# Row maxima of attention scores: one reduction over two PSUM banks in place of two over one bank each

## The diff under test

From head 1 on, a use covers a whole query tile: TensorE writes both halves of its scores to banks 3 and 4, and one reduction reads the 1,024 values of the pair and writes the maximum. So there are 8 such uses in slots 6, 8, ..., 20, and the transpose in slot 23, 9 in all. Before a use, TensorE waits until the reduction of the use before has ended, as both hold the same two banks; before, it waited for the last but one. The small reduction of the two halves' maxima (L1169) falls away from head 1 on. The first use of a head waits for both halves of the projected queries and keys at once. Head 0's 17 uses keep their three banks and their order.

```diff
-MUSES = 2 * TB + 1
+MUSES, WUSES = 2 * TB + 1, TB + 1
...
-        SLOTS = {6 + k: k for k in range(MUSES - 1)}
-        SLOTS[23] = MUSES - 1
+        SLOTS = {6 + 2 * k: k for k in range(TB)}
+        SLOTS[23] = WUSES - 1
+
+        def uses(h):
+
+            return MUSES + (h - 1) * WUSES if h else 0
...
 # TensorE
             def project(h, half, blocks=range(CB)):
 
                 out_bank = project_bank(h, half)
-                if h != 1:
-                    pe.wait_ge(m_free, h * MUSES + half + 1)
+                if h >= 2:
+                    pe.wait_ge(m_free, uses(h))
...
+            def m_products(h, i, half, MB):
 
                 s = h % 2
...
+                near = [j for j in (i - 1, i, i + 1) if 4 * half <= j < 4 * half + 4]
+                mm = pe.matmul(MB, QA[s][0:KROWS, i * P:(i + 1) * P], KA[s][0:KROWS, half * CH:(half + 1) * CH],
+                               start=True, stop=True)
+                for j in near:
+                    mm = pe.matmul(MB[:, (j % 4) * P:(j % 4 + 1) * P], DM[s][:, (i - j + 1) * P:(i - j + 2) * P],
+                                   rev, start=False, stop=True, skip_group_check=True)
+                return mm
+
+            def m_use(h, u):
+
+                pe.wait_ge(m_free, uses(h) + u)
+                if u < TB:
+                    if u == 0:
+                        pe.wait_ge(qk_hi, h * 2 + 2)
+                        pe.wait_ge(qk_lo, h * 2 + 2)
+                        for half in range(2 if h >= 2 else 0):
                             pe.wait_ge(qk_cp[half], 32 * (h - 1))
...
+                    for half in range(2):
+                        mm = m_products(h, u, half, bank(3 + half))
                     mm.then_inc(m_rdy, 1)
                 else:
                     pe.wait_ge(mx_rdy, h + 1)
-                    pe.transpose(MB[0:TB, 0:P], mx[:, :], ident).then_inc(m_rdy, 1)
+                    pe.transpose(bank(4)[0:TB, 0:P], mx[:, :], ident).then_inc(m_rdy, 1)
...
 # VectorE
+            def m_read(h, u):
+
+                if u < TB:
+                    dve.wait_ge(m_rdy, uses(h) + u + 1)
+                    if u == 0:
+                        dve.wait_ge(mx_rdy, h)
+                    ins = nc.vector.tensor_reduce(mx[:, u:u + 1], pair(3), AX.X, ALU.max)
+                    ins.then_inc(m_free, 1)
+                    if u == TB - 1:
+                        dve.wait_ge(m_free, uses(h) + TB)
+                        dve.sem_inc(mx_rdy, 1)
+                else:
                     dve.sem_inc(m_free, 1)
```

More of the change, by code:

```diff
@@ L321, in end_phase @@
             alone(eng)
-        SLOTS = {6 + k: k for k in range(MUSES - 1)}
-        SLOTS[23] = MUSES - 1
+        SLOTS = {6 + 2 * k: k for k in range(TB)}
+        SLOTS[23] = WUSES - 1
+        def uses(h):
+            return MUSES + (h - 1) * WUSES if h else 0
         EARLY = 9
-        def mbank(h, u):
-            return bank(3 + (h + u) % 2)
         def query_half(h, u):
@@ L337, in project_bank @@
         def project_bank(h, half):
-            return bank(7 - half) if h == 1 else bank(half) if h == 0 else mbank(h, half)
+            return bank(7 - half) if h == 1 else bank(half) if h == 0 else bank(3 + half)
         def first_mbank(u):
@@ L430, in load_head @@
                 if h >= 2:
-                    sp.wait_ge(m_rdy, (h - 1) * MUSES)
+                    sp.wait_ge(m_rdy, uses(h - 1))
                 for side in range(2):
@@ L583, in project, with m_first @@
                     mm.then_inc(pj_rdy, 1)
-            def m_use(h, u, first=False):
-                s = h % 2
[L588 to L603, removed]
+            def m_first(u):
+                MB = first_mbank(u)
+                if u >= 3:
+                    pe.wait_ge(m_free, u - 2)
+                if u < MUSES - 1:
+                    i, half = query_half(0, u)
+                    if u in (0, TB // 2):
+                        pe.wait_ge(qk_first, half + 1)
+                    if u == 0:
+                        pe.wait_ge(base_rdy, 1)
+                        pe.wait_ge(dm_ld[0], 32)
+                    m_products(0, i, half, MB).then_inc(m_rdy, 1)
+                else:
+                    pe.wait_ge(mx_rdy, 1)
+                    pe.transpose(MB[0:TB, 0:P], mx[:, :], ident).then_inc(m_rdy, 1)
@@ L604, in m_use @@
+            def m_use(h, u):
[5 more added lines that the diff above has]
+                        for half in range(2 if h >= 2 else 0):
                             pe.wait_ge(qk_cp[half], 32 * (h - 1))
-                    if u == 0:
                         pe.wait_ge(base_rdy, h + 1)
-                        pe.wait_ge(dm_ld[s], h // 2 * 32 + 32)
@@ L608, in m_use @@
[L608 to L613, removed]
+                        pe.wait_ge(dm_ld[h % 2], h // 2 * 32 + 32)
@@ L704, in head @@
                         if nxt is not None and last:
-                            m_use(nxt, MUSES - 1)
+                            m_use(nxt, WUSES - 1)
                         if nxt is None and 3 * j + q - EARLY < CB + TB:
@@ L716, in _ @@
             for u in range(MUSES):
-                m_use(0, u, True)
+                m_first(u)
                 for i, after in enumerate(FILL):
@@ L848, in max_row @@
             def max_row(h):
-                act.wait_ge(m_rdy, h * MUSES + MUSES)
+                act.wait_ge(m_rdy, uses(h + 1))
                 if h >= 3:
                     act.wait_ge(row_ld, 16 * (h - 2))
-                nc.scalar.activation(mrow[h % 2][:, :], mbank(h, MUSES - 1)[0:TB, 0:P], ACT.Copy, scale=-1.0).then_inc(mrow_cp, 1)
+                nc.scalar.activation(mrow[h % 2][:, :], bank(4)[0:TB, 0:P], ACT.Copy, scale=-1.0).then_inc(mrow_cp, 1)
             def w_head(k):
@@ L1092, in _ @@
             nc.vector.tensor_scalar(accg[:, 1, :], accr[:, :], stat[:, 1:2], None, ALU.mult).then_inc(mom_rdy, 1)
-            dve.sem_inc(m_free, 2)
             def finish_norm(which, meanwhile=lambda: None):
@@ L1155, in qk_rests, with m_first @@
                                                in1=KB[s][64:P, cols], op0=ALU.mult, op1=ALU.subtract).then_inc(qk_lo, 1)
[L1157 to L1163, removed]
+            def m_first(u):
+                MB = first_mbank(u)
+                dve.wait_ge(m_rdy, u + 1)
                 if u < MUSES - 1:
-                    i, half = query_half(h, u)
+                    i, half = query_half(0, u)
                     nc.vector.tensor_reduce(mxp[:, i, half:half + 1], MB, AX.X, ALU.max).then_inc(m_free, 1)
                     if u == MUSES - 2:
-                        dve.wait_ge(m_free, h * MUSES + u + 3)
+                        dve.wait_ge(m_free, MUSES - 1)
                         nc.vector.tensor_reduce(mx[:, :], mxp[:, :, :], AX.X, ALU.max).then_inc(mx_rdy, 1)
@@ L1172, in m_read @@
                         qs = slice(half * TB // 2, (half + 1) * TB // 2)
-                        nc.vector.tensor_tensor(QA[s][MROW:MROW + TB, half * CH:(half + 1) * CH].rearrange("p (a q) -> p a q", a=TB // 2),
+                        nc.vector.tensor_tensor(QA[0][MROW:MROW + TB, half * CH:(half + 1) * CH].rearrange("p (a q) -> p a q", a=TB // 2),
                                                 MB[0:TB, 0:P].unsqueeze(1).to_broadcast((TB, TB // 2, P)), mxmask[:, qs, :],
@@ L1176, in m_read @@
                     dve.wait_ge(row_rdy, 2)
+                    dve.sem_inc(m_free, 1)
+            def m_read(h, u):
+                if u < TB:
+                    dve.wait_ge(m_rdy, uses(h) + u + 1)
+                    if u == 0:
+                        dve.wait_ge(mx_rdy, h)
[4 more added lines that the diff above has]
+                        dve.sem_inc(mx_rdy, 1)
+                else:
                     dve.sem_inc(m_free, 1)
@@ L1251, in _ @@
                     qk_rests(0, 1)
-                m_read(0, u, True)
+                m_first(u)
             for h in range(NH):
```

## What the kernel has to compute

```python
# layer 0: attention with 8 heads, T = 1024 positions, 64 features a head
xi = jnp.einsum('bcft,hc->bhft', x, w_in)
xr = xi.reshape(B, h * f, T)
v = xr.reshape(B, h, f, T).transpose(0, 1, 3, 2)
qk = jnp.einsum('bct,dc->bdt', xr, w_qk)
...
sim = jnp.einsum('bhnd,bhmd->bhnm', q, k)
sim = (sim + bias) * scale            # bias by bucket of the relative position
attn = jax.nn.softmax(sim, axis=-1)   # needs a maximum for each query row
out = jnp.einsum('bhnm,bhmd->bhnd', attn, v)
...
# layer 1: gate with a threshold
gate = jax.nn.sigmoid(jnp.einsum('bcnd,ed->bcne', coeffs, W) + b)
gated = coeffs * gate
return jnp.where(jnp.abs(gated) < threshold, jnp.float32(0.0), gated)
```

## The kernel as it stood

| what | value |
|---|---|
| time before, median of 2 runs | 546.54 us (546.04 to 547.04) |
| profiled execution, its time | 545.53 us |
| its span, slowest core (core 0) | 543.6 us |
| spans of the cores | 543.6, 542.4, 542.3, 540.3, 543.3, 543.2, 530.4, 531.2 us |
| granted TensorE clock, mean of each core | 0.912 to 0.919 on cores 0 to 5, 0.966 and 0.963 on cores 6 and 7 |
| TensorE busy | 489.0 us (90%) |
| VectorE busy | 365.1 us (67%) |
| ScalarE busy | 310.3 us (57%) |
| chain that ended last | TensorE 75%, VectorE 14%, ScalarE 5%, DMA 3% |
| reductions L1166 (128x512) | 128 of 685 ns, 84.2 us busy |
| TensorE idle before L609 | 9.4 us, of it 7.9 us until a reduction L1166 ended |
| period of one head (from one reduction L1169 to the next) | 31.1 us at clock 0.81 (214.8 to 245.9 us), 28.5 us at clock 1.00 (245.9 to 274.4 us) |

### Profiler output for the unedited kernel

The page is one execution under the profiler, slowest core; times in us unless marked ns, Lnnn a source line. Parts: engine busy times, 40 slices in busy tenths (PEclk is TensorE's granted clock), DMA queues, the critical chain, the costliest instruction groups (busy, mean ns, idle before and its releaser), DMA issues.

```text
span 543.6 us, 8615 instructions; the slowest of 8 cores (530.4 to 543.6 us)
## 1 busy us (share of the span) xinstructions
PE 489.0 (90%) x3394; PEld 262.0 (48%) x3394; DVE 365.1 (67%) x537; ACT 310.3 (57%) x459; POOL 166.8 (31%) x123
## 2 busy tenths in 40 slices
PE   1799869799999999999898789489999999999996
PEld 0334344365556555555555468324444444444444
DVE  1687698887878877778888548896654444443324
ACT  3379669676657677667777584573433333333222
POOL 0000064150605224150606141033453444434222
PEclk9899988788888888889999799779999999999999
DMA  8999759902011010202010350000111111111111
GB/s 222 350 334 333 224 62 270 336 18 41 4 29 13 11 33 1 44 0 42 1 35 1 126 174 14 0 0 20 59 52 46 43 56 40 58 40 58 40 58 59
DMA packets 21880, 45.49 MB, mean 84 GB/s; under 512 B 8384, under 2 KB 10944, under 8 KB 20816
## 3 DMA queue, kind: packets, MB, share of 16 engines
q1 hardware_dynamic: 21840, 44.94, 27.8%
HBM read 34.93 MB, written 8.42 MB: 80 GB/s over the span
## 4 chain that ended last, share of the span: by engine, by line
PE 75%; DVE 14%; ACT 5%; DMA 3%; issue 2%; POOL 0%; SPq 0%; ACTq 0%; DVEq 0%
PE ps L768 31%; PE ps L580 8%; DVE area L1183 5%; PE ps L609 5%; PE ps L659 5%; PE ps L635 4%; PE ps L636 4%; PE ps L532 3%; PE ps L640 3%; ACT area L888 3%; PE ps L537 3%; PE ps L661 2%; PE ps L742 2%; DMA xT<-x 2%; DVE mxp L1166 2%
## 5 line engine op out<-in xcount | busy, mean ns | idle before, releaser
L768 PE MATMUL ps<-area,WH 128*128 128x512 f16 (+1 forms) x528 | 154.0, 375 | 0.0
L966 POOL TENSOR_TENSOR area<-area 128x1024 f16<-128x1024 f32 x24 | 51.3, 2138 | 162.1 <-ACT area L888 162.1
L768 PE MATMUL ps<-area,WL 128*128 128x512 f16 (+1 forms) x264 | 99.1, 375 | 0.0
L1166 DVE TENSOR_REDUCE mxp<-ps 128x1 f32<-128x512 f32 x128 | 84.2, 685 | 17.9 <-PE ps L612 14.9
L888 ACT ACTIVATE area<-area 128x1024 f16<-128x1024 f32 x64 | 67.7, 1058 | 39.0 <-PE ps L661 38.4
L878 ACT ACTIVATE area<-ps 128x512 f32<-128x512 f32 x128 | 72.5, 593 | 15.5 <-PE ps L640 11.5
L768 PEld LDWEIGHTS ps<-area,WH 128*128 128x128 f16 x528 | 51.9, 98 | 60.1 <-issue 1.1
L1183 DVE TENSOR_TENSOR area<-area 128x1024 f16<-128x1024 f32 x40 | 58.0, 1452 | 17.2 <-ACT area L888 16.6
L659 PE MATMUL ps<-area 128*128 128x129 f16 x512 | 63.1, 230 | 3.8 <-DVE area L1183 2.1
L1017 POOL TENSOR_TENSOR yT<-xrT,xT 128x512 f32<-128x512 f32 (+1 forms) x32 | 40.1, 1252 | 82.1 <-DVE xrT L1328 82.1
L609 PE MATMUL ps<-area 112*128 112x512 f16 x128 | 52.8, 420 | 9.4 <-DVE mxp L1166 7.9
(11 more groups left out here) (159 smaller groups left out, 720.1 us busy)
## 6 DMA issues: line engine op xcount, KB each, us to landing
xT<-x SPq DMA_DIRECT2D x16, 1024.0 KB, 14.7
xT<-x_own SPq DMA_DIRECT2D x8, 1024.0 KB, 16.9
out<-yT SPq DMA_DIRECT2D x31, 256.0 KB, 2.7
xT<-W SPq DMA_DIRECT2D x2, 2048.0 KB, 19.4
WL<-w_qk SPq DMA_DIRECT2D x1, 1792.0 KB, 20.9
area<-bias_vectors SPq DMA_DIRECT2D x16, 96.0 KB, 4.0
area<-area SPq DMA_DIRECT2D x24, 64.0 KB, 2.1
area<-bias_vectors SPq DMA_DIRECT2D x16, 48.0 KB, 4.4
```

The source lines that it names most:

```text
L768: mm = pe.matmul(bank(n % 4)[:, 0:z - a], wp[:, k, e * P:(e + 1) * P], gp[s][:, k, a:z], start=(k == 0 and l == 0), stop=(k == TB - 1 and ...
L966: nc.gpsimd.tensor_tensor(Plo[j % 2], P32[j % 2], Phi[j % 2], ALU.subtract).then_inc(lo_pool, 1)
L1166: nc.vector.tensor_reduce(mxp[:, i, half:half + 1], MB, AX.X, ALU.max).then_inc(m_free, 1)
```

## On the chip

The kernel now needs 1.6% more time.

The changed kernel takes 555.57 us (median of 11 runs, 553.60 to 556.07), the kernel before 546.46 us (median of 10 runs, 545.73 to 547.04). The ratio is 1.0163, with a 95% interval of 1.0146 to 1.0181: slower by 1.6%. The profiled execution took 556.08 us, its span is 554.2 us.

What follows compares the result with a forecast made beforehand. The prediction took TensorE as the limit at clock 0.81 and a loop through ScalarE and VectorE at full clock; 4 x 1.3 + 3 x 2.0 = 11.2 us added gave 558 us, range 548 to 564 us.

Steps and rivals of the forecast that it cites:

- the band to which the forecast gave 0.45: Whole kernel: a time within 2% of the kernel before, chance 0.45.
- the likeliest outcome it named: Whole kernel: slower by over 2%, chance 0.52.
- VectorE's saving: VectorE in a head: 16 reductions become 8 of about 1.22 us, saving some 0.7 us of an engine with slack.
- The three stalls: Slots 8, 12 and 18: TensorE waits for 1.22 us of reduction in place of 0.65 us, 1.7 us a head together.
- the early products: Slot 8: four half uses in place of three stand ahead of its closing product, delaying the loop about 0.3 us.
- those 2.0 us: Each of three fast heads, at full clock: growth of about 2.0 us from the stalls and the additional half use.
- TensorE's own queue was to hide part of the delay: Heads at clock 0.81: the queue hides some of the 2.0 us, leaving 1.3 us a head.
- TensorE is the limit at this clock: Heads at clock 0.81: TensorE is busy 30.2 of 31.1 us, so the slow clock makes it the limit.
- one of the slow heads: The seven heads that prepare maxima for the next: four slow ones were counted at 1.3 us each.
- The way to the other side: Heads at clock 0.81: TensorE, waiting more, gets full clock; 31.1 us becomes 30.5 us a head, the whole 550 us.

## Review

### Why the prediction was right in its direction and range, and where its steps missed

**The main cause.** The forecast was 558 us in a range of 548 to 564 us; 555.57 us were measured, against 546.46 us before. That is 1.6% slower, in the band to which the forecast gave 0.45; the likeliest outcome it named, slower by over 2%, did not come. The kernel is slower because TensorE, with a single pair of banks for the scores of the maxima, has to sit out a whole reduction of 1.22 us where it had waited for one of 0.65 us, at places where that reduction stands behind other VectorE work. This is shown directly: with every product, slot and wait of the change kept and only the reduction cut to 0.69 us, a head of the later six takes 28.44 us in place of 29.51 us at clock 1.00 (28.48 us before the change) and 31.25 us in place of 32.32 us at clock 0.81 (31.25 us before), and the whole 549.17 us. If the grouping of the products two by two cost the time whatever the reduction's length, those heads would have stayed at 29.51 and 32.32 us. With the grouping kept and a reduction for each bank put back, so that the first bank is free after one of them, the head takes 29.03 us.

**VectorE's saving was worth nothing, as said.** VectorE's busy time fell by 12.7 us (365.1 to 352.4 us), about half of it by fewer reductions and half by shorter rests, and no head got shorter.

**The three stalls and the early products: right at clock 1.00, where about 2.0 us of delay were foreseen.** Three stalls of 0.57 us and 0.3 us for products that stand ahead of the loop make 2.0 us. Laid on the kernel before at the output's last addition, the changed kernel's delay grows by 0.75, 0.86 and 0.51 us in a head at clock 1.00, 2.12 us together. With the short reduction 0.51 us of it is left, so some 1.6 us belong to the longer reduction, where the three stalls were put at 1.7 us.

**The step that failed is that a head at clock 1.00 would grow by those 2.0 us; it grew by 1.03 us.** The forecast took the rest of the probabilities (the VectorE operation that subtracts their float16 head from the float32 values) as a fixed length. It isn't: where it starts while a GpSimd operation of the same loop runs, it ends 1.08 us after that one, however early it started. In the kernel before, the two rests that count took 1.60 and 2.24 us, in the changed kernel, which reaches them later, 1.23 and 1.52 us, so 1.09 of 2.12 us were given back. With the GpSimd operation behind the second of these left out of both kernels, the second rest takes 1.22 us in both, and the change costs 1.73 us a head in place of 1.03 us. The Trainium skill has a rule for this under "SBUF — State Buffer", section "SBUF: two separate sides": a VectorE operation with two SBUF inputs and a GpSimd operation that reads SBUF take a shared port pair as an exclusive lock, and the second one waits until the first is through. This case's traces agree with that rule: five overlaps in three kernels end 1.08 to 1.10 us after GpSimd's end, where the rest alone takes 1.23 us.

**At clock 0.81 the sum came near by luck.** There 1.3 us a head were foreseen, because TensorE's own queue was to hide part of the delay; 1.07 us were measured. But nothing was hidden: in such a head the delay grows by 0.80, 0.93 and 0.53 us, 2.26 us together, a little more than at clock 1.00. It is the rests again, 1.23 and 1.40 us in place of 1.47 and 2.35 us, that give 1.19 us back. That TensorE is the limit at this clock, the step on which the term rests, does not hold either: with one GpSimd operation left out, a head of the kernel before fell from 31.25 to 30.24 us although TensorE was busy 97% of it.

**Head 0 was counted as one of the slow heads, at 1.3 us, and lost 2.4 us or more.** From its own maxima to the first output it takes 36.4 in place of 34.0 us at clock 1.00, and 39.4 or more in place of 36.9 us at clock 0.81. In the kernel before, both rests were short in this head, 1.23 us each, so there was nothing to give back; the second one started 0.1 us ahead of GpSimd's operation. In the changed kernel it comes second and takes 1.51 us (clock 1.00) or 1.40 us (clock 0.81). Take that off, and head 0 lost 2.1 us at clock 1.00 and 2.3 us at clock 0.81, the same delay as in the later heads. With that GpSimd operation left out of both kernels, head 0 takes 36.12 in place of 34.00 us at clock 1.00, 2.12 us more. TensorE's idle time of up to 2.49 us ahead of the first products for the maxima looked like the cause, and wasn't: with the two halves of a head's first tile started apart again, so that this idle time fell to 0.47 us, head 0 still took 39.2 us and the kernel 556.33 us, because VectorE's order held back the first reduction anyway.

**The sum came out near for opposite misses.** The later six heads cost 6.2 us on the slowest profiled core, where 3 x 1.3 + 3 x 2.0 = 9.9 us were foreseen, and head 0 cost 3.8 us in place of 1.3 us, 1.3 us of it by a stretch at half clock that came late on that core.

**The way to the other side did not open.** It was that TensorE, idler than before, would be granted the full clock. In a head at clock 0.81 it is busy 30.44 of 32.31 us, 94%, in place of 97%, and the clock was 0.81 all the same. Over all executions listed core by core, 26 of 96 cores of the changed kernel had a mean clock of 0.96 or more, and 68 of 168 of the kernel before.

```profile
171.67:203.98 32.31, 30.44 (x245) 17.78 (x243) 22.38 (x25) 20.92 (x33) 10.12 (x7) 0.81 0.11 19
```

### What to carry to other kernels

When two small buffers are merged into one large one, count the time from the last product to the release of the buffer: a saved instruction on an engine with slack is worth nothing, and the longer hold is paid wherever that engine has other work ahead of the release. Before a delay is multiplied by the number of stalls, look at what else runs at those moments: an operation that waited for another engine's absorbed half of the delay here, and in head 0, where it had not waited before, it began to. A term that comes out near the measured number is no proof of its reason. And an idle time goes only where nothing stands right behind it: try the next wait in the trace before you blame the first.

### What the runs showed of the hardware that was not expected

**Who comes second waits, in both directions.** In head 0 of the kernel before (core 6), VectorE's rest started 0.11 us ahead and kept its 1.23 us, and GpSimd's subtraction took 2.40 us. In head 0 of the changed kernel (core 2), GpSimd started first and kept its usual 1.42 us, and the rest took 1.51 us:

```profile
112.53 1.23 DVE L1183 TENSOR_TENSOR area<-area 128x1024 f16<-128x1024 f32 x1
112.64 2.40 POOL L954 TENSOR_TENSOR area<-xrT,area 128x512 f16<-128x512 f32 x1 [0.18 <-POOL area L951]
```

```profile
113.86 1.42 POOL L967 TENSOR_TENSOR area<-xrT,area 128x512 f16<-128x512 f32 x1 [0.18 <-POOL area L964]
...
114.85 1.51 DVE L1206 TENSOR_TENSOR area<-area 128x1024 f16<-128x1024 f32 x1 [0.27 <-ACT area L901]
```

Earlier in head 0 of the changed kernel, on core 0, GpSimd's own rest of the probabilities, usually 2.13 us, started 0.10 us behind VectorE's and took 3.11 us.

The reductions from PSUM, one input and no SBUF, ran beside GpSimd at full speed: 1.19 us at 266.45 us, under an operation of GpSimd (L979) of 2.13 us from 266.37 us on.

**Merging two reductions saves little when they run back to back.** One reduction over 1,024 values took 1.22 us, one over 512 alone 0.69 us, but four of the small ones in a row took 2.60 us, 0.65 us each, so the merged one saves only some 0.08 us of 1.30 us. The Trainium skill, "VectorE: DVE Perf Modes", section "The TRN2 errata — SBUF-src ops pay a fixed extra latency per instruction", has a measured fixed term of about 150 cycles at 0.96 GHz for operations in SBUF, and 120 cycles in its table for those that read PSUM. Carried over to these reductions, one element a cycle, an estimate with 150 cycles is 1.22 and 0.69 us, as the trace has for single ones; with 120 cycles it is 1.19 and 0.66 us.

**A short stretch at half clock costs by where it falls.** In head 0 the granted clock was 0.50, TensorE's lower level of 1.2 GHz, for about 3 us on cores of both kernels. In the changed kernel this stretch lay at about 99 to 102 us on core 1, and at about 105 to 108 us on core 0, where TensorE had just stood idle from 102 to 104 us. Busy time in one microsecond of it (length, then TensorE, its weight loads, VectorE, ScalarE and GpSimd, then the clock), first core 1, then core 0:

```profile
100.00:101.00 1.00, 1.00 (x5) 0.57 (x4) 0.94 (x4) 0.37 (x1) 0.00 (x0) 0.50 0.95 311
```

```profile
106.00:107.00 1.00, 1.00 (x5) 0.39 (x4) 0.78 (x1) 0.15 (x1) 1.00 (x1) 0.50 0.99 388
```

On core 1 it lay in front of a wait that was there anyway, and head 0 took 39.37 us; on core 0 it fell behind that wait, and head 0 took 40.69 us, 1.3 us more. That core was the slowest of the profile. With the two halves of a head's first tile started apart, head 0 took 39.23 or 39.24 us on three cores without such a stretch and on three with an early one, and 40.56 and 40.54 us on two with a late one.
